# Eight-core decoder: score maxima as K entries, second quantisation by token, setup tables on ScalarE, query from PSUM, window sums by projections

## What was changed

In the cross attentions b and x, the negated maxima, in three bf16 parts, become three further rows of the query operand (written by a DMA per sequence), against rows of ones in the key operand; the separate one-hot matmul is gone. The maxima are split and transposed per sequence. In block g the eight 128x128 tiles of a sequence are transposed to token order in PSUM, one reduction gives its maximum, ScalarE scales and rounds from PSUM, and eight bf16 transposes bring the quantised values back. In block a the query stays in PSUM and VectorE multiplies two windows per instruction; the last sums of weighted values are left to PSUM: the projection runs over three partial sums in place of one. Several setup tables are written by ScalarE in place of VectorE, and the bias split is shorter. The strings of turns are new for every engine.

```diff
+MAX_ROW = {"b": ROWS + 1, "x": ROWS}
...
-    e.wait_ge(*dve("wd_zero"))
-    for g in range(4):
-        r = slice(32 * g, 32 * g + 32)
-        wd_g = e.tensor_copy(wd[r, g, :], k["fw2"][r, :])
-    wd_g.then_inc(*done("wd"))
...
+    for g in range(4):
+        r = slice(32 * g, 32 * g + 32)
+        wd_g = e.copy(k["fire_w"][r, g, :], k["fw2"][r, :])
+    wd_g.then_inc(*done("wd"))
+    yield
     for i in range(8):
         b, half = i // 2, i % 2
+        if i == 4:
+            k["need"](e, k["ld"]("ident"))
+            e.copy(k["ident_bf"][:], k["ident"][:]).then_inc(*done("ident_bf"))
+            e.wait_ge(ld["expand"], 16)
+            e.copy(k["expand_bf"][:].rearrange("p a b -> p (a b)"), k["expand"][:]).then_inc(*done("expand_bf"))
+            e.copy(k["pick"][:], spread(k["rows_of"], 2, 128)).then_inc(*done("pick"))
+            e.copy(k["of_max_bf"][:], k["of_max"]).then_inc(*done("of_max"))
+            yield
...
-    for name, bias in (("bw1", "bv1_c"), ("bwx", "bvx_c"), ("bvw", "bvf")):
-        for j in range(KT):
-            column = e.tensor_scalar(k[name][:, j, :], k["ones"][:], k[bias][:, j:j + 1], None, ALU.mult)
-        column.then_inc(*done(name))
-    rest, part = k["bias_rows"], k["bias_part"]
+    rest = k["bias_rows"]
     e.memset(rest[32:64, :], 0.0).then_inc(*done("no_bias"))
     yield
     e.wait_ge(ld["bias_rows"], 48)
@@ -511,21 +507,13 @@
         e.wait_ge(*pe("bw" + tag))
         e.tensor_tensor(rest[p, :], rest[p, :], ps[p, i - 2, 0:D], ALU.add).then_inc(*done("bias" + tag))
     e.wait_ge(*dve("biasx"))
-    for i in range(3):
+    for i in range(2):
         e.tensor_copy(k["bias3"][:], rest[:]).then_inc(*done(f"bias_r{i}"))
         e.wait_ge(*dve(f"bias_r{i}"))
-        e.tensor_copy(part[:, i, :], k["bias3"][:]).then_inc(*done(f"bias_p{i}"))
-        e.wait_ge(*dve(f"bias_p{i}"))
-        if i < 2:
-            e.tensor_tensor(rest[:], rest[:], part[:, i, :], ALU.subtract).then_inc(*done(f"bias_s{i}"))
-            e.wait_ge(*dve(f"bias_s{i}"))
-    e.tensor_scalar(part[:, 0, :], part[:, 0, :], k["third"][:, 0:1], None, ALU.mult).then_inc(*done("bias_m0"))
-    for i in (1, 2):
-        e.wait_ge(*dve(f"bias_m{i - 1}"))
-        e.scalar_tensor_tensor(out=part[:, 0, :], in0=part[:, i, :], scalar=k["third"][:, i:i + 1], in1=part[:, 0, :], op0=ALU.mult,
-                               op1=ALU.add).then_inc(*done(f"bias_m{i}"))
-    e.wait_ge(*dve("bias_m2"))
-    e.tensor_copy(k["bias3"][:], part[:, 0, :]).then_inc(*done("bias3"))
+        e.scalar_tensor_tensor(out=rest[:], in0=k["bias3"][:], scalar=k["later"][:, i:i + 1], in1=rest[:], op0=ALU.mult,
+                               op1=ALU.add).then_inc(*done(f"bias_s{i}"))
+        e.wait_ge(*dve(f"bias_s{i}"))
+    e.tensor_copy(k["bias3"][:], rest[:]).then_inc(*done("bias3"))
...
-    e.tensor_reduce(a[:], w[:], AX.X, ALU.add, apply_absolute_value=True).then_inc(*done(name + "_abs"))
...
+    for name, bias in (("bw1", "bv1_c"), ("bwx", "bvx_c"), ("bvw", "bvf")):
+        e.copy(k[name][:], spread(k[bias], 2, 128)).then_inc(*s.act.now(name))
+    yield
+    for name in ("w1t", "w2t"):
+        e.wait_ge(ld["f_" + name], 16)
+        e.activation(k[name][:], k["f_" + name][:], ACT.Abs, accum_out=k["a_" + name][:]).then_inc(*s.act.now(name + "_abs"))
+        yield
...
-        (("_cv", [128, HT * N], F32), ("amx", [128, B, T], F32), ("hq", [128, HT, B, T], BF16)),
+         ("xqb", [128, B, D], BF16), ("xqT", [128, KT, B, T], BF16), ("back", [128, B, T], F32), ("side", [128, 2, B, T], F32)),
+
+        (("_cv", [128, HT * N], F32), ("ro0", [128, HID], F32), ("_pads", [128, 16], F32), ("hqT", [128, B, HID], BF16), ("hq", [128, HT, B, T], BF16)),
+
+        (("ro1", [128, HID], F32),),
...
+def pair_of_windows(tile, w):
+
+    return bass.AP(tile.tensor, tile.offset + w, [list(tile.ap[0]), [1, 2], [TP, KT * B], [1, T]])
+
+
+def pair_of_slots(ring, first, step):
+
+    return ring[:, first:first + step + 1:step].rearrange("p s k b t -> p s (k b) t")
...
-    ring, q = t["ring"], halves(t["q"])
-    for w in (0, 1, 2, 4, 5, 6):
-        if w == 0:
-            e.wait_ge(*act("a_k"))
-        if w == RING:
-            e.wait_ge(*pe("a_sc0"))
-        e.tensor_tensor(halves(ring[:, w % RING]), q, halves(t["kp"])[:, :, w:w + T], ALU.mult).then_inc(*done(f"a_qk{w}"))
-        yield
+    ring, q = t["ring"], bank(c, 0)
+    for w, freed in ((0, act("a_k")), (2, pe("a_v")), (4, pe("a_sc0"))):
+        e.wait_ge(*freed)
+        e.tensor_tensor(pair_of_slots(ring, w % RING, 1), spread(q, 1, 2), pair_of_windows(t["kp"], w), ALU.mult).then_inc(*done(f"a_qk{w + 1}"))
+        yield
+    e.tensor_tensor(halves(ring[:, 2]), q, halves(t["kp"])[:, :, 6:6 + T], ALU.mult).then_inc(*done("a_qk6"))
+    yield
...
-    def weighted(w, slot):
+    def weighted(w, first, step):
         e.wait_ge(*pe(f"a_e{w}"))
-        e.tensor_tensor(halves(ring[:, slot]), bank(c, w % 2), halves(t["vp"])[:, :, w:w + T], ALU.mult).then_inc(*done(f"a_pv{w}"))
+        e.tensor_tensor(pair_of_slots(ring, first, step), c.ps.rearrange("p i (a t) -> p i a t", t=T), pair_of_windows(t["vp"], w - 1),
+                        ALU.mult).then_inc(*done(f"a_pv{w}"))
 
     e.wait_ge(*act("a_v"))
-    for w in range(4):
-        weighted(w, w)
-        yield
-    for w, slot, free in ((4, 1, "a_ac1"), (5, 3, "a_ac3"), (6, 1, "a_ac4")):
-        e.wait_ge(*pool(free))
-        weighted(w, slot)
-        yield
-    e.wait_ge(*dve("a_pv6"))
-    e.tensor_tensor(flat(ring[:, 0]), flat(ring[:, 0]), flat(ring[:, 1]), ALU.add).then_inc(*done("a_ac6"))
-    yield
-    e.wait_ge(*pool("a_ac5"))
-    e.wait_ge(*dve("a_ac6"))
-    e.tensor_tensor(flat(ring[:, 3]), flat(ring[:, 0]), flat(ring[:, 2]), ALU.add).then_inc(*done("a_oT"))
+    weighted(1, 0, 1)
+    yield
+    weighted(3, 2, 1)
+    yield
+    e.wait_ge(*pool("a_ac1"))
+    e.wait_ge(*pool("a_ac3"))
+    weighted(5, 1, 2)
+    yield
+    e.wait_ge(*pe("a_e6"))
+    e.wait_ge(*pool("a_ac4"))
+    e.tensor_tensor(halves(ring[:, 1]), bank(c, 0), halves(t["vp"])[:, :, 6:6 + T], ALU.mult).then_inc(*done("a_pv6"))
...
-    cv = t["cv"]
-    yield from peak_vector(e, c, HT // 2 - 1)
-    e.wait_ge(*dve("g_ax3"))
-    e.tensor_tensor(flat(t["amx"]), flat(t["peak"][:, 0]), flat(t["peak"][:, 1]), ALU.max).then_inc(*done("g_ax"))
-    yield
-    e.wait_ge(*pe("g_aT"))
-    e.tensor_reduce(qs[:, 4, :], ps[:, 0, 0:N].rearrange("p (b f) -> p b f", b=B), AX.X, ALU.max).then_inc(*done("g_ah"))
-    e.wait_ge(*dve("g_ah"))
-    e.tensor_scalar(qs[:, 4, :], qs[:, 4, :], 2e-5, None, ALU.max).then_inc(*done("g_clh"))
-    e.wait_ge(*dve("g_clh"))
-    e.reciprocal(qs[:, 5, :], qs[:, 4, :]).then_inc(*done("g_rch"))
-    e.tensor_scalar(qs[:, 7, :], qs[:, 4, :], k["w2t_back"][:, 0:1], None, ALU.mult).then_inc(*done("g_bkh"))
-    e.wait_ge(*dve("g_rch"))
-    e.tensor_scalar(qs[:, 6, :], qs[:, 5, :], 127.0, None, ALU.mult).then_inc(*done("g_sch"))
-    yield
-    e.wait_ge(*pe("g_sb"))
-    for b in range(B):
-        e.tensor_tensor(cv[:, :, b, :], cv[:, :, b, :], spread(ps[:, 1, T * b:T * b + T], 1, HT), ALU.mult).then_inc(*done(f"g_mu{b}"))
-        yield
-    for b in range(B):
+    for b in range(B):
+        e.wait_ge(*pe(f"g_t{b}"))
+        e.tensor_reduce(qs[:, 4, b:b + 1], flat(ps), AX.X, ALU.max, apply_absolute_value=True).then_inc(*done(f"g_ah{b}"))
+        e.wait_ge(*dve(f"g_ah{b}"))
+        e.tensor_scalar(qs[:, 5, b:b + 1], qs[:, 4, b:b + 1], 2e-5, 1.0 / 127, ALU.max, ALU.mult).then_inc(*done(f"g_zh{b}"))
+        e.wait_ge(*dve(f"g_zh{b}"))
+        e.reciprocal(qs[:, 6, b:b + 1], qs[:, 5, b:b + 1]).then_inc(*done(f"g_sch{b}"))
+        e.tensor_scalar(qs[:, 7, b:b + 1], qs[:, 5, b:b + 1], k["w2t_back"][:, 0:1], None, ALU.mult).then_inc(*done(f"g_bkh{b}"))
+        yield
         e.wait_ge(*act(f"g_ro{b}"))
-        e.tensor_scalar(t["hq"][:, :, b, :], cv[:, :, b, :], -ROUND, None, ALU.add).then_inc(*done(f"g_r2{b}"))
+        e.tensor_scalar(t["hqT"][:, b], t[f"ro{b}"], -ROUND, None, ALU.add).then_inc(*done(f"g_r2{b}"))
         yield
     for b in range(B):
         e.wait_ge(*pe(f"g_o{b}"))
-        e.wait_ge(*dve("g_bkh"))
+        e.wait_ge(*dve(f"g_bkh{b}"))
...
-def peak_vector(e, c, i):
-
-    t, dve, done = c.t, c.dve.at, c.dve.now
-    e.wait_ge(*c.act.at(f"g_ab{i}"))
-    if i == 1:
-        one, two = t["size"][:, 0:2], t["size"][:, 2:4]
-    else:
-        e.wait_ge(*dve(f"g_ax{i - 1}"))
-        one, two = t["peak"], t["size"][:, 2 * (i % 2):2 * (i % 2) + 2]
-    e.tensor_tensor(flat(t["peak"]), flat(one), flat(two), ALU.max).then_inc(*done(f"g_ax{i}"))
...
-    e.wait_ge(*pe("a_q"))
-    e.copy(flat(t["q"]), ps[:, 0, :]).then_inc(*done("a_q"))
-    yield
     e.wait_ge(*pool("a_pad"))
     e.wait_ge(*pe("a_k"))
     e.copy(halves(t["kp"])[:, :, PAD:PAD + T], bank(c, 1)).then_inc(*done("a_k"))
     yield
     e.wait_ge(*pe("a_v"))
-    e.copy(halves(t["vp"])[:, :, PAD:PAD + T], bank(c, 0)).then_inc(*done("a_v"))
```

(142 more changed lines are left out.)

173 lines of the change are left out of this document (76 added, 97 removed).

## The program it belongs to

```python
x = x + L0_attn(ln(x))        # a: attention over a window of 7 tokens, 16 heads, softmax weights scaled by a small network
x = x + L0_xattn(ln(x), ctx)  # b: cross attention, masked, no q/k/v projections
x = x + L0_ffn(ln(x))         # f: 64 slots, top 8, one GRU step
x = x + L1_attn(ln(x))        # 1: causal attention with a position bias
x = x + L1_xattn(ln(x), ctx)  # x: cross attention with projections
x = x + L1_ffn(ln(x))         # g: two ternary-weight linears around a convolution

def act_quant(x):
    scale = 127.0 / clip(max(abs(x), axis=-1), 1e-05)   # one scale per token
    return clip(round(x * scale), -128, 127) / scale

def L1_ffn(x):
    h = bit_linear(x, w1)              # 256 -> 1024
    h = silu(depthwise_conv1d(h) + b)  # 3 taps over tokens
    return bit_linear(h, w2)           # 1024 -> 256; act_quant of h over its 1024 channels
```

## The kernel as it stood

| | us |
|---|---|
| median of 3 runs | 462.12 |
| range of the runs | 459.23 to 462.15 |
| the profiled execution's own time | 463.24 |
| its span, slowest core (core 1) | 461.1 |
| spans of the 8 cores | 446.5 to 461.1 |
| PE busy (TensorE matmul) | 373.4 (81%) |
| DVE busy (VectorE) | 349.9 (76%) |
| ACT busy (ScalarE) | 253.3 (55%) |
| POOL busy (GpSimd) | 162.1 (35%) |
| chain that ended last | PE 50%, DVE 31%, ACT 7%, issue 6%, POOL 3%, DMA 2% |

### Its profile

One profiled execution on the slowest core, in us unless ns is written; L12 is line 12 of the kernel. 1 busy time (PEld: TensorE's weight loads), 2 busy tenths in 40 slices (PEclk: granted clock), 3 DMA queues, 4 the chain that ended last, 5 costly groups with the idle time before them and its releaser, 6 DMA issues.

```text
span 461.1 us, 9011 instructions; the slowest of 8 cores (446.5 to 461.1 us)
## 1 busy us (share of the span) xinstructions
PE 373.4 (81%) x3518; PEld 295.8 (64%) x3518; DVE 349.9 (76%) x784; ACT 253.3 (55%) x425; POOL 162.1 (35%) x257
## 2 busy tenths in 40 slices
PE   0897887687849899999999999999979988833336
PEld 0786556355437787787876788888868777621214
DVE  2558779979999545655789895858357798999987
ACT  2445123325125656466585546463754997988643
POOL 3905200765977633101123303130231322234230
PEclk9999778657866778888899999999998999985557
DMA  7992001142242231000224413041350500000001
GB/s 186 262 297 85 1 1 68 48 139 69 70 131 76 73 105 36 1 1 0 71 68 137 128 46 105 2 138 36 83 160 0 138 3 2 24 0 1 1 0 68
DMA packets 32922, 32.97 MB, mean 71 GB/s; under 512 B 5312, under 2 KB 30880, under 8 KB 32880
## 3 DMA queue, kind: packets, MB, share of 16 engines
q1 hardware_dynamic: 32208, 31.34, 24.0%
q10 hardware_dynamic: 672, 1.07, 1.0%
HBM read 12.40 MB, written 1.05 MB: 29 GB/s over the span
## 4 chain that ended last, share of the span: by engine, by line
PE 50%; DVE 31%; ACT 7%; issue 6%; POOL 3%; DMA 2%; SPq 0%; DVEq 0%; POOLq 0%; ACTq 0%
PE banks L1366 7%; PE banks L1403 4%; PE banks L1521 4%; PE banks L1395 4%; PE banks L1479 3%; DVE chain_m L777 3%; PE banks L1441 3%; PE banks L1383 2%; PE banks L1442 2%; DVE chain_arena L914 2%; PE banks L459 2%; DVE chain_arena L1075 2%; DVE chain_arena L870 2%; PE banks L1496 2%; PE banks L1357 2%
## 5 line engine op out<-in xcount | busy, mean ns | idle before, releaser
L777 DVE TENSOR_REDUCE chain_m<-banks 128x4 f32<-128x512 f32 x64 | 41.5, 685 | 17.6 <-PE banks L1395 17.5
L1751 POOL TENSOR_TENSOR chain_arena<-chain_arena 128x512 bf16<-128x512 f32 x24 | 29.2, 1223 | 50.6 <-ACT chain_arena L1170 50.3
L1185 ACT ACTIVATE chain_arena<-banks 128x1024 f32<-128x1024 f32 x32 | 32.5, 1021 | 12.5 <-PE banks L1442 12.3
L1137 ACT ACTIVATE chain_xn<-chain_xa,chain_nm,chain_rs 128x256 f32<-128x256 f32 x48 | 27.6, 631 | 19.5 <-POOL chain_nm L1736 19.4
L1395 PE MATMUL banks<-chain_arena 96*128 96x128 bf16 (+1 forms) x384 | 32.4, 233 | 6.7 <-issue 4.7
L1441 PE MATMUL banks<-chain_xn,of_max_bf 96*128 96x128 bf16 x256 | 35.4, 233 | 1.3 <-ACT chain_arena L1185 1.1
L1442 PE MATMUL banks<-chain_arena 97*128 97x128 bf16 (+1 forms) x256 | 35.3, 233 | 0.0
L1395 PEld LDWEIGHTS banks<-chain_arena 96*128 96x128 bf16 (+1 forms) x384 | 25.8, 105 | 13.0 <-issue 7.2
L1731 POOL TENSOR_SCALAR chain_ng<-chain_sv 128x2 f32<-128x2 f32 x24 | 5.7, 238 | 78.5 <-DVE chain_sv L768 78.4
L1833 POOL TENSOR_TENSOR chain_arena<-chain_arena 128x256 f32<-128x256 f32 x16 | 18.3, 1146 | 42.2 <-DVE chain_arena L1075 42.2
L1441 PEld LDWEIGHTS banks<-chain_xn,of_max_bf 96*128 96x128 bf16 x256 | 26.8, 106 | 3.9 <-ACT chain_arena L1185 2.1
(11 more groups left out here) (311 smaller groups left out, 1059.6 us busy)
## 6 DMA issues: line engine op xcount, KB each, us to landing
chain_arena<-chain_arena SPq DMA_DIRECT2D x144, 128.0 KB, 2.4
chain_xn<-in_ctx SPq DMA_DIRECT2D x4, 256.0 KB, 5.9
chain_xa<-in_x SPq DMA_DIRECT2D x4, 256.0 KB, 6.3
late<-in_w1t SPq DMA_DIRECT2D x1, 1024.0 KB, 11.8
f_w2t<-in_w2t SPq DMA_DIRECT2D x1, 1024.0 KB, 13.6
out<-chain_xa SPq DMA_DIRECT2D x4, 256.0 KB, 2.2
wqkv0T<-in_wqkv0T ACTq DMA_DIRECT2D x1, 768.0 KB, 7.7
wihT<-in_whh SPq DMA_DIRECT2D x1, 768.0 KB, 8.3
```

Of the source, the lines that this page charges most:

```text
L777: e.tensor_reduce(m, s.rearrange("p (j o) t -> p j o t", o=2), AX.X, ALU.max, negate=True).then_inc(*c.dve.now(f"{tag}_mx{u}"))
L1137: e.activation(out, source, ACT.Identity, scale=t["rs"][:, b:b + 1], bias=t["nm"][:, b:b + 1]).then_inc(*done(f"{tag}_xn{b}"))
L1185: e.activation(flat(t["p"][:, u % 2]), flat(ps), ACT.Exp, scale=SCALE).then_inc(*done(f"{tag}_ex{u}"))
L1751: e.tensor_tensor(flat(t["P" + name][:, 2]), flat(t["r" + name]), flat(t["P" + name][:, 1]), ALU.subtract).then_inc(*c.pool.now(f"{tag}_{n ...
```

## Expected

The prediction took TensorE as the limit in the middle, VectorE as fuller at the start and nearly alone at the end. Middle -30, start +5, end -8 +3, waits +8 gave -22: 440 us, range 423 to 457.

## Measured

Run time went down by 3.6%.

The kernel after took 445.35 us (median of 4 runs, 442.18 to 449.34), the kernel before 460.68 us beside it: a ratio of 0.964 with a 95% interval of 0.954 to 0.974, so faster by about 16 us. The forecast was 440 us in a range of 423 to 457. The direction and the range held; most of the terms of the sum did not. In some executions part of the cores run at a lower granted clock and the time is some per cent longer: the medians in us count these executions, the ratios leave them out, and the profile of the kernel before is of such a one (cores 0 and 1 at 0.85, the others at 0.89 to 0.91).

The account below looks back on a forecast made before the run.

Parts of the forecast that it names:

- Middle: 256 one-hot matmuls, 35.4 us busy, 30 us of span.: Stretch where TensorE is the limit: removing the cross attentions' 256 one-hot matmuls, 35.4 us busy, shortens the span by 30 us.
- Start: VectorE's relief of 20 us against 22 us of TensorE, +5.: Start: VectorE loses 20 us (adds, setup), TensorE gains 22 us of projections (64 at 0.35 us), partly exposed: 5 us longer.
- End: -8 for VectorE's relief, +3 for steps in series.: End, second quantisation: VectorE keeps about 8 us less; transposes, reduction and rounding one after the other give back some 3.
- TensorE's total hardly falls.: Whole kernel: TensorE's work moves from its full stretch to those where it has idle time, its total nearly unchanged.
- +8 because the chains wait for each other, among them for the DMA.: Estimated 8 us longer because chains still wait for each other, among them for the DMA that lays out the maxima.

## Review

### Why the range held and most terms were wrong

**The main cause.** The kernel is faster because VectorE lost work at the start: the two adds per chain ahead of block a's projection, and the setup tables that ScalarE now writes. The kernel after took 0.964 of the time of before. In the new order of turns, putting the adds back in place of the projection of partial sums gave 0.987, which is 10 us more; the tables back on VectorE gave 0.974, some 5 us, with intervals that overlap; both, together with the one-hot matmuls, gave 0.994, 14 of the 16 us. The start shows it without that noise: block a's last projection began at 134.7 us after and at 153.6 us before (medians of the eight cores), and adds and tables put back moved it by 9.2 and 7.3 us, together by 16.9 us. The one-hot matmuls put back moved neither it nor the end. Of the 10 us that came with the adds, the adds themselves account for some 5 to 9: comparing kernels that differ in the adds alone, 5 us where each chain has one projection (0.987 against 0.975) and 9 us where TensorE is kept as busy as after (0.983 against 0.964).

**"Middle: 256 one-hot matmuls, 35.4 us busy, 30 us of span."** This step failed, twice. First the size: the 35.4 us of the row were shared with the row of the partner matmuls (35.3 us), because a matmul of 0.22 us starts every 0.056 us; their price at full clock is 256 x 0.056 = 14 us. Then the exposure: with them put back into the kernel after, without the rows of maxima, the ratio was 0.956, and with as many useless matmuls beside the rows 0.962, against 0.964. TensorE's busy time was then 367 us in place of 359.6 (medians of the cores), and the kernel no longer: gaps took them, or the slightly higher clock (0.95 against 0.94) paid for them. The middle, from block a's last projection to block x's, became 5.6 us longer, and it is as long with the one-hot matmuls (251 us) as without (252.5), so a row that says 48 of 50 us busy did not mean that each matmul taken out shortens it. The 5.6 us arise late: block 1's last projection still came 20.8 us earlier than before, and from it to block x's last one it took 74.6 us in place of 67.1. What that stretch waits for was not isolated.

**"Start: VectorE's relief of 20 us against 22 us of TensorE, +5."** Wrong in sign. The end of the start came 18.9 us earlier. The 22 us for the further projections were over-sized: on core 4 the row of 96 instructions took 21.6 us where that of 32 had taken 10.7 us, so 64 more cost 10.9 us (12.8 us as a median of the cores), at a higher clock (0.97 and 0.86, against 0.80 and 0.83 before). The forecast had taken its 0.35 us each from core 1 of the kernel before, where the clock of the stretch was 0.72. The relief of VectorE was sized about right: adds and tables put back together raised its busy time by 16.7 us (319.2 to 335.9 us, medians of the cores). It counted almost in full, 16.9 us at the end of the start, since VectorE was 43 of 50 us busy there and TensorE waited for it in order: with the adds back it stood 15.4 us in four turns.

**"End: -8 for VectorE's relief, +3 for steps in series."** The stretch behind block x's last projection took 51.2 us in place of 52.8: 1.6 us instead of 5. The transposes cost no more than was put down (10.4 us for 64 f32 against 12, 5.4 us for 64 bf16 against 9). The share of the second quantisation stays open: with the old one put back alone into the new order of turns the programs came to wait for each other without end, so there is no time for it.

**"TensorE's total hardly falls."** This held, and by more than was said: as medians of the cores its busy time went from 356.0 to 359.6 us. The kernel gained 16 us with no relief of TensorE at all.

**"+8 because the chains wait for each other, among them for the DMA."** This wait is real, but the order of turns decides its size: 3.3 us of TensorE's time in the kernel after. With the rows of maxima alone put on the kernel before it was 20.3 us, and that kernel took 480.5 us, 17 us more than before; there one DMA on another queue served both sequences, which may be part of it.

**The clock.** With one projection in the new order the clock fell, from 0.95 to 0.80 between 60 and 110 us and from 0.88 to 0.72 between 110 and 160 us (medians of the cores), which looks like the cause of that kernel's 10 us. With unused matmuls beside it, it was 0.90 and 0.83 again and the ratio 0.983, not clearly less than 0.987. So the clock is not what made the start longer. But it is not free of suspicion for a smaller part: with the unused matmuls a gain of 3 us can hide behind the 3 us by which they delay the projection, and with both the adds and the further projections left out the start was as short as after, the clock 0.88 and 0.78, and 5 us were lost behind it for a reason that I could not settle.

**The order of turns.** It does not give the gain by itself: with adds, tables and one-hot matmuls undone it is worth 3 us, together with the parts that stayed (the query read from PSUM, two windows per instruction, the bias split, the second quantisation), none of which was tried alone. But the sums left to the projection were worth nothing without it: put alone on the kernel before they gave a ratio of 1.001 (0.997 to 1.005), as VectorE then stood 14 us for the projection, in place of 3, and there the start was no shorter. The tables were not tried alone on the kernel before.

**Why 440 us was near to 445.** Wrong terms cancelled, and that was luck: the middle, with the 8 us for waits counted to it, was forecast at -22 us and came out at +5.6; the start was forecast at +5 and came out at -18.9; the end at -5 and came out at -1.6.

### What to carry to other kernels

Price a pipelined matmul by the distance of the starts in the timeline, not by its row's busy time, most of all where two lines alternate. Where several programs share in-order engines by a fixed string of turns, look for the engine that others stand for in the stretch in question: here 8 us of its work there were worth 5 to 9 us, and 14 us of matmuls on the busiest engine were worth nothing. What such a part is worth can hang on the string. So test it in both directions, alone on the old and undone in the new: here one part measured 0 us in one order and 10 us in the other.

### What the hardware showed that I had not expected

- 256 further 128x128 bf16 matmuls cost no time in a kernel whose TensorE is busy 82% of the span and over 95% of some stretches (49.07 of 50 us): ratio 0.962 with them, 0.964 without. Its granted clock was 0.95 with them and 0.94 without.
- Matmuls that each load their own weights (96 or 97 rows, 128 columns) started every 56 ns at full clock, each lasting 0.22 us, so two alternating lines of 256 were each shown as some 33 us busy.
- 64 more f32 projection instructions raised TensorE's busy time by 10.9 us only on core 4, at a higher granted clock of their stretch; a mean instruction took 381 ns where it had taken 495 ns.
- A small DMA within the core, waited for by an engine in order, cost 20.3 us in eight waits (3.6 us the longest) in one order of turns and 3.3 us in two waits in the other.
